# Scale and shift of the second layer's context rows in small pieces inside the first cross-attention's loop, with weights laid over idle operands

**Trace summary.** The page is one execution under the profiler, slowest core; times in us unless marked ns, Lnnn a source line. Parts: engine busy times, 40 slices in busy tenths (PEclk is TensorE's granted clock), DMA queues, the critical chain, the costliest instruction groups (busy, mean ns, idle before and its releaser), DMA issues.

```text
span 319.1 us, 4813 instructions; the slowest of 8 cores (311.6 to 319.1 us)
## 1 busy us (share of the span) xinstructions
PE 274.4 (86%) x1908; PEld 216.8 (68%) x1908; DVE 183.9 (58%) x354; ACT 123.6 (39%) x210; POOL 54.1 (17%) x36
## 2 busy tenths in 40 slices
PE   8569999999899939998869897698988898979975
PEld 8556879999898516665546586598987677744532
DVE  4785988777732498652104388988883054472223
ACT  1248024444867753445103220543556322241110
POOL 0053300000202595005000000614330020000000
PEclk9779999999999987999999997999999999997999
DMA  6992688755041600046899921305110182054940
GB/s 144 273 349 79 152 240 255 229 176 163 3 173 37 228 0 0 2 132 196 297 315 342 316 96 79 99 2 198 37 65 0 28 261 111 5 194 122 297 175 9
DMA packets 8934, 46.89 MB, mean 147 GB/s; under 512 B 1488, under 2 KB 1744, under 8 KB 5840
## 3 DMA queue, kind: packets, MB, share of 16 engines
q1 hardware_dynamic: 8912, 46.59, 46.1%
HBM read 42.32 MB, written 0.07 MB: 133 GB/s over the span
## 4 chain that ended last, share of the span: by engine, by line
PE 58%; DVE 21%; DMA 11%; issue 5%; ACT 4%; SPq 1%; DVEq 0%; ACTq 0%
DMA raw<-in_e 4%; DMA slot<-in_f_h 4%; DMA slot<-in_wk 3%; PE psB L592 3%; DVE workspace L1085 3%; DVE workspace L779 3%; PE psA L1003 3%; PE psA L1197 3%; PE psB L1197 3%; PE psA L74 3%; PE psE L83 2%; PE psF L74 2%; PE psF L76 2%; PE psF L75 2%; PE psE L1453 2%
## 5 line engine op out<-in xcount | busy, mean ns | idle before, releaser
L256 POOL TENSOR_TENSOR pl<-workspace,ph 128x1152 fp32r<-128x1152 f32 x6 | 15.9, 2654 | 69.1 <-ACT ph L250 69.1
L74 PE MATMUL psE<-ctx_hi,ph 128*128 128x258 f32 x68 | 20.0, 294 | 3.2 <-POOL pl L256 1.7
L74 PE MATMUL psF<-ctx_hi,ph 128*128 128x258 f32 x68 | 20.2, 296 | 0.0
L105 PE MATMUL psE<-ident 128*128 128x128 f32 x120 | 18.2, 321 | 1.5 <-POOL ident L371 1.5
L76 PE MATMUL psF<-ctx_hi,pl 128*128 128x258 f32 x68 | 19.3, 283 | 0.0
L76 PE MATMUL psE<-ctx_hi,pl 128*128 128x258 f32 x68 | 19.2, 283 | 0.0
L75 PE MATMUL psF<-ctx_lo,ph 128*128 128x258 f32 x68 | 19.2, 283 | 0.0
L75 PE MATMUL psE<-ctx_lo,ph 128*128 128x258 f32 x68 | 19.2, 282 | 0.0
L1003 PE MATMUL psA<-slot,workspace 128*64 128x256 f32 x128 | 15.1, 383 | 4.5 <-DMA slot<-in_f_h 2.4
L105 PEld LDWEIGHTS psE<-ident 128*128 128x128 f32 x120 | 17.7, 235 | 1.6 <-POOL ident L371 1.5
L243 ACT ACTIVATE turned<-turned 128x1024 f32<-128x1024 f32 x8 | 8.5, 1061 | 24.9 <-DVE turned L457 24.9
(11 more groups left out here) (356 smaller groups left out, 685.8 us busy)
## 6 DMA issues: line engine op xcount, KB each, us to landing
slot<-in_e SPq DMA_DIRECT2D x12, 768.0 KB, 5.2
slot<-in_f_h SPq DMA_DIRECT2D x8, 1024.0 KB, 7.6
workspace<-workspace SPq DMA_DIRECT2D x32, 128.0 KB, 2.5
slot<-in_f_w SPq DMA_DIRECT2D x3, 1024.0 KB, 6.4
slot<-in_wk SPq DMA_DIRECT2D x2, 1024.0 KB, 9.4
slot<-in_wq SPq DMA_DIRECT2D x2, 1024.0 KB, 11.8
slot<-in_wv SPq DMA_DIRECT2D x2, 1024.0 KB, 14.3
slot<-in_wo SPq DMA_DIRECT2D x2, 1024.0 KB, 13.8
```

What stands on the lines that cost most here:

```text
L74: pe.matmul(out, lh, rh, start=start, stop=False)
L105: pe.matmul(bank[:, 0:P], k.ident[:, :], k.ident[:, :], start=True, stop=True)
L256: engine.tensor_tensor(w.pl[e % 2][:, 0:w.tiles, :], pr, w.ph[e % 2][:, 0:w.tiles, :].bitcast(F32), ALU.subtract).then_inc(w.rested, 1)
```

**Timings so far.**

| what | value |
|---|---|
| time, median of 3 runs | 318.58 us (317.6 to 319.57) |
| the profiled execution's own time, and its span | 320.88 us, 319.1 us |
| spans of the 8 cores | 311.6 to 319.1 us |
| busy: PE, PEld, DVE, ACT, POOL | 274.4, 216.8, 183.9, 123.6, 54.1 us |
| chain that ended last: PE, DVE, DMA, issue, ACT | 58%, 21%, 11%, 5%, 4% |
| read from HBM | 42.32 MB |

**Task.**

```python
x = x + L0_xattn(layernorm(x), ctx)             # 16 heads of 64, 1024 context rows, rope on keys, scores clipped at 11
x = x + L0_attn(layernorm(x))                   # differential self-attention over 64 rows, group norm
x = x + L0_ffn(layernorm(x))                    # silu gate, two 1024x1024 layers with gelu, 1024 -> 256
x = x + L1_xattn(ctx, layernorm(x), mask)       # below
x = x + L1_attn(layernorm(x))                   # 8 query heads, one key head
x = x + L1_ffn(layernorm(x))                    # 32 experts, top 8, and a shared one

def L1_xattn(ctx, latents, mask):
    xn = layer_norm(ctx, g_x, b_x)              # (ctx - mean) * rstd * g_x + b_x
    ln = layer_norm(latents, g_l, b_l)
    q = ln @ Wq
    k, v = split(concat([xn, ln]) @ Wkv)        # 1024 + 64 keys, 16 heads of 64
    out = softmax(mask(q @ k.T * 64 ** -0.5)) @ v
    return layer_norm(out @ Wout, g_o, b_o)
```

**Patch.** GpSimd's scale and shift of `raw` become sixteen instructions of 128x256 that follow the low parts of the rows at the start of the first cross-attention's loop, and TensorE then turns rows that are scaled already, so ScalarE copies 128x512 in one instruction where it scaled two halves. The turns and the high and low parts of the turned rows and of the key weights move from the loop's end and the self-attention into the loop's last turns; the causal masks are built ahead of the loop's end. The high and low parts of the rows are made while the second square layer runs. One key unit moves from the feed-forward layer to the self-attention, and the self-attention's unit goes ahead of its norm's transposes. Four named regions (rows, turned rows, probabilities, key weights) serve as places for weights too: four of the eight square weights go over the rows and probabilities of the first cross-attention, and each of the seventeen expert entries has one place, eleven over the regions and six over other buffers (`raw`, `turned`, key slots, a weight slot).

```diff
+    ctx1_gained_pool(pool, k)
+    attn0_masks_pool(pool, k)
...
+        if j == PAIRS - 4:
+            ctx1_weights_scalar(a, k, 0)
         if j == PAIRS - 3:
-            ctx1_weights_scalar(a, k, 0)
+            ctx1_gain_scalar(a, k, 0)
+        if j == PAIRS - 2:
+            ctx1_gain_scalar(a, k, 1)
+            ctx1_weights_scalar(a, k, 1)
     copy_sums(PAIRS - 3)
     weigh_normalise(a, k, w, PAIRS - 2)
     weigh_copy_values(a, k, w, PAIRS - 3, 1, k.psD)
     copy_sums(PAIRS - 2)
-    ctx1_gain_scalar(a, k, 0)
+    ctx1_gain_scalar(a, k, 2)
     weigh_normalise(a, k, w, PAIRS - 1)
     weigh_copy_values(a, k, w, PAIRS - 2, 1, k.psD)
     copy_sums(PAIRS - 1)
     weigh_copy_values(a, k, w, PAIRS - 1, 1, k.psD)
-    ctx1_gain_scalar(a, k, 1)
+    ctx1_gain_scalar(a, k, 3)
...
+        if j >= PAIRS - 3:
+            ctx1_turn_tensor(pe, k, j - PAIRS + 3)
+    ctx1_turn_tensor(pe, k, 3)
...
+        pe.wait_ge(c.shifted, KT)
...
-    for d in range(KD):
-        last = a.activation(k.gainedT[r % 2][:, d, :], ctx1_bank(k, r)[:, d, :], ACT.Identity, scale=k.table("g1")[:, d:d + 1],
-                            bias=k.table("b1")[:, d:d + 1])
-    last.then_inc(c.gained, 1)
+    a.activation(k.gainedT[r % 2], ctx1_bank(k, r), ACT.Copy).then_inc(c.gained, 1)
     a.wait_ge(c.gained, r + 1)
     a.activation(k.hiT[:, :, round_cols(r)], k.gainedT[r % 2], ACT.Copy).then_inc(c.turned_hi, 1)
...
-    a.wait_ge(k.c0.w.summed, PAIRS)
+    a.wait_ge(k.f0.squared, 2)
     a.activation(k.hi[:, 1:K9, 0:D], k.raw[:, :, :], ACT.Copy).then_inc(c.rows_hi, 1)
...
+        if r == 2:
+            ctx1_weights_pool(pool, k, 1)
...
+def ctx1_gained_pool(pool, k):
+    c = k.p1
+    pool.wait_ge(*k.ctx_rows_loaded)
+    pool.wait_ge(k.c0.rows_lo, KT)
+    for u in range(KT):
+        pool.tensor_tensor(k.raw[:, u, :], k.raw[:, u, :], k.ctx_rows[:, 0, :], ALU.mult).then_inc(c.multiplied, 1)
+        pool.wait_ge(c.multiplied, u + 1)
+        pool.tensor_tensor(k.raw[:, u, :], k.raw[:, u, :], k.ctx_rows[:, 1, :], ALU.add).then_inc(c.shifted, 1)
+
+
 def ctx1_rows_pool(pool, k):
     c = k.p1
-    wide = [P, KT, D]
-    pool.wait_ge(k.ctx_rows_loaded, 16)
-    pool.tensor_tensor(k.raw[:, :, :], k.raw[:, :, :], k.ctx_rows[:, 0:1, :].to_broadcast(wide), ALU.mult).then_inc(c.multiplied, 1)
-    pool.wait_ge(c.multiplied, 1)
-    pool.tensor_tensor(k.raw[:, :, :], k.raw[:, :, :], k.ctx_rows[:, 1:2, :].to_broadcast(wide), ALU.add).then_inc(c.shifted, 1)
+    pool.wait_ge(k.f0.squared, 2)
+    pool.memset(k.hi[:, :, D:D + 2].bitcast(F32), 1.0)
+    pool.memset(k.lo[:, :, D:D + 2].bitcast(F32), 0.0).then_inc(k.zeroed, 1)
+    pool.wait_ge(k.zeroed, 2)
+    pool.memset(k.hi[N:P, 0, 0:D].bitcast(F32), 0.0)
+    pool.memset(k.lo[N:P, 0, 0:D].bitcast(F32), 0.0).then_inc(k.zeroed, 1)
+    pool.wait_ge(k.zeroed, 3)
     pool.wait_ge(c.rows_hi, 1)
     pool.tensor_tensor(k.lo[:, 1:K9, 0:D], k.raw[:, :, :], k.hi[:, 1:K9, 0:D].bitcast(F32), ALU.subtract).then_inc(c.rows_lo, 1)
...
+def attn0_masks_pool(pool, k):
+    t = k.a0
...
-    ctx1_gain_scalar(a, k, 2)
-    ctx1_gain_scalar(a, k, 3)
+    keys1_take(a, k, 1)
     a.wait_ge(t.projected, 1)
     a.activation(t.qk, k.psE[:, :], ACT.Copy).then_inc(t.taken, 1)
     a.wait_ge(t.turned, 1)
     a.activation(t.qkT, k.psD[:, :].rearrange("p (c q) -> p c q", c=BLOCKS), ACT.Copy).then_inc(t.turned_copied, 1)
-    ctx1_weights_scalar(a, k, 1)
...
-    ctx1_turn_tensor(pe, k, 2)
-    ctx1_turn_tensor(pe, k, 3)
     keep_clock(pe, k, k.psF, 9)
+    keys1_make(pe, k, 1)
...
-    ctx1_rows_scalar(a, k)
-    keys1_take(a, k, 1)
...
+        if layer == 0:
+            ctx1_rows_scalar(a, k)
...
-                        if layer == 0:
-                            keys1_make(pe, k, 1)
...
+    rows_size, turned_size, probs_size, weights_size = 4 * K9 * (D + 2) + 24, 4 * KD * K9 * P, 4 * K9 * P, 4 * KD * INNER
+    rows_region, turned_region = sc.region("rows_region", 2 * rows_size), sc.region("turned_region", 2 * turned_size)
+    probs_region, weights_region = sc.region("probs_region", 4 * probs_size), sc.region("weights_region", 2 * weights_size)
...
-    h = {(layer, g, part): (f"f0_h{layer + 1}{2 * g + part}", i.f0_h[layer, g, part], (k.f0.squared, 2 * layer + g + 1))
-         for layer in range(2) for g in range(2) for part in range(2)}
-
-
-    slots = [sb(f"slot{u}", [P, SLOT]) for u in range(SLOTS - 1)] + [spare] + [k.raw[:, :, :].rearrange("p k d -> p (k d)")] + [
-        turned[:, :], ws[:, 6 * S:8 * S]]
+    slots = {u: (sb(f"slot_{u}", [P, SLOT]), u) for u in "abcdefg"}
+    slots["h"] = (spare, "h")
+    slots["raw"], slots["turned"] = (k.raw[:, :, :].rearrange("p k d -> p (k d)"), "raw"), (turned[:, :], "turned")
+    for region, of in (("probs", probs_region), ("rows", rows_region)):
+        for n in range(2):
+            slots[f"{region}_h{n}"] = sc.within(of, f"{region}_h{n}", n * 4 * SLOT, [P, SLOT]), f"{region}{n}"
+    for region, of, count in (("turned", turned_region, 3), ("weights", weights_region, 2), ("probs", probs_region, 3),
+                              ("rows", rows_region, 3)):
+        for n in range(count):
+            slots[f"{region}_e{n}"] = sc.within(of, f"{region}_e{n}", n * 4 * EXPERT, [P, EXPERT]), f"{region}{n}"
     scored = lambda chunk: (k.c1.scored, GROUPS9 * (chunk + 1))
+    read0, read1 = (k.c0.w.summed, PAIRS), (k.c1.w.summed, 2 * PAIRS)
+    made = (k.c1.latents_made, 1)
+    h = lambda layer, g, part: (f"f0_h{layer + 1}{2 * g + part}", i.f0_h[layer, g, part])
+    e1 = lambda j: (f"e1_{j}", i.e1[j])
     k.stream = Stream(sc, slots, [
-        ("wk0", i.wk0, (k.c0.wk_lo, 2), 0), ("wq0", i.wq0, (k.q0.projected, 1), 1), ("wv0", i.wv0, (k.c0.w.valued, PAIRS), 2),
-        ("wo0", i.wo0, (k.c0.fold.done, 1), 3), ("wk1", i.wk1, (k.p1.wk_lo, 2), 4), ("a0_qk", i.a0_qk, (k.a0.projected, 1), 5),
-        ("a0_vc", i.a0_vc, (k.a0.fold.done, 2), 6), ("f0_w1", i.f0_w1, (k.f0.upped, 2), 0), ("f0_w2", i.f0_w2, (k.f0.upped, 2), 1),
-        ("keys0", None, scored(0), 7), ("keys1", None, scored(1), 4), ("keys2", None, scored(2), 5), ("keys3", None, scored(3), 8),
-        (*h[0, 0, 0], 2), (*h[0, 0, 1], 3), (*h[0, 1, 0], 6), (*h[0, 1, 1], 0), (*h[1, 0, 0], 1), (*h[1, 0, 1], 2), (*h[1, 1, 0], 3),
-        (*h[1, 1, 1], 6), ("f0_w3", i.f0_w3, (k.f0.fold.done, 3), 0), ("wq1", i.wq1, (k.q1.projected, 2), 1),
-        ("wv1", i.wv1, (k.c1.w.valued, 2 * PAIRS), 2), ("wo1", i.wo1, (k.c1.done, 1), 3), ("a1_wq", i.a1_wq, (k.a1.projected, 1), 6),
-        ("a1_small", i.a1_small, (k.a1.fold.done, 4), 0), ("a1_wo", i.a1_wo, (k.a1.fold.done, 4), 1),
-        ("turned", None, (k.c1.latents_turned, 1), 9), ("rows", None, (k.a1.n.var_ready, k.a1.n.nth), 10),
-        *((f"e1_{j}", i.e1[j], (k.e1.downed, j + 1), (7, 4, 5, 9, 8, 2, 3, 10, 6, 0, 1)[j % 11]) for j in range(COUPLES))])
-    k.keys1 = [slots[(7, 4, 5, 8)[p // 2]][:, p % 2 * S:p % 2 * S + S] for p in range(PAIRS)]
+        ("wk0", i.wk0, "a", None), ("wq0", i.wq0, "b", None), ("wv0", i.wv0, "c", None), ("wo0", i.wo0, "d", None),
+        ("wk1", i.wk1, "e", None), ("a0_qk", i.a0_qk, "f", None), ("a0_vc", i.a0_vc, "g", None),
+        ("f0_w1", i.f0_w1, "a", (k.c0.wk_lo, 2)), ("f0_w2", i.f0_w2, "b", (k.q0.projected, 1)),
+        (*h(0, 0, 0), "probs_h0", read0), (*h(0, 0, 1), "probs_h1", read0), (*h(0, 1, 0), "rows_h0", read0),
+        (*h(0, 1, 1), "rows_h1", read0), (*h(1, 0, 0), "c", (k.c0.w.valued, PAIRS)), (*h(1, 0, 1), "d", (k.c0.fold.done, 1)),
+        (*h(1, 1, 0), "g", (k.a0.fold.done, 2)), (*h(1, 1, 1), "a", (k.f0.upped, 2)), ("f0_w3", i.f0_w3, "b", (k.f0.upped, 2)),
+        ("wq1", i.wq1, "c", (k.f0.squared, 3)), ("wv1", i.wv1, "d", (k.f0.squared, 3)), ("wo1", i.wo1, "g", (k.f0.squared, 4)),
+        ("a1_wq", i.a1_wq, "a", (k.f0.squared, 4)), ("a1_small", i.a1_small, "b", (k.f0.fold.done, 3)),
+        (*e1(0), "turned_e0", made), (*e1(1), "turned_e1", made), (*e1(2), "turned_e2", made), (*e1(3), "weights_e0", made),
+        (*e1(4), "weights_e1", made), ("a1_wo", i.a1_wo, "c", (k.q1.projected, 2)), (*e1(5), "turned", (k.c1.latents_turned, 1)),
+        (*e1(6), "h", scored(0)), (*e1(7), "e", scored(1)), (*e1(8), "f", scored(2)), (*e1(9), "raw", scored(3)),
+        (*e1(10), "probs_e0", read1), (*e1(11), "probs_e1", read1), (*e1(12), "probs_e2", read1), (*e1(13), "rows_e0", read1),
+        (*e1(14), "rows_e1", read1), (*e1(15), "rows_e2", read1), (*e1(16), "d", (k.c1.w.valued, 2 * PAIRS))])
```

More of the change, by code:

```diff
@@ L40 @@
 ROUTED_SCALING = 2.5
-SLOTS = 8
 SLOT = 2048
+EXPERT = 6 * D
 TABLES = (("g0", KD), ("b0", KD), ("g1", KD), ("b1", KD), ("chan", 3), ("lqk", 4 * H // 2), ("heads", 8), ("causal", N),
@@ L112, in __init__ @@
     def __init__(self, sc, slots, entries):
[L113 to L121, removed]
+        sems = {u: sc.sem(f"loaded_{u}") for u in dict.fromkeys(sem for _, sem in slots.values())}
+        self.slots, self.loaded = {u: of for u, (of, _) in slots.items()}, {u: sems[sem] for u, (_, sem) in slots.items()}
```

(71 more changed lines are left out.)

**Predicted.** Bound in turns by TensorE and VectorE's operations between its products, transfers ending waits only in feed-forward layer and experts. Sum: -6.6 - 2.4 - 1.5 - 1.5 + 1.5 + 0.5 = -10.0 us; predicted 308.5 us, 304 to 313 us.

**Outcome.** New time over old: 0.9687, so faster.

The changed kernel takes 308.91 us (median of 4 runs, 308.49 to 309.41) against 318.75 us (median of 4) before: 9.84 us less, a ratio of 0.9687 with a 95% interval of 0.9655 to 0.9718. The profiled execution's cores span 304.2 to 307.2 us, against 311.6 to 319.1 us.

A forecast was written before the change was run, and what follows sets the result against it.

The forecast's parts named there:

- the largest gain: Self-attention: VectorE's four SBUF-only products fall from 9.35 us to 2.8 us once GpSimd is idle there, 6.6 us less.
- the 0.5 us charged for a key unit: Self-attention: the key unit made ahead of the norm's transposes adds 0.5 us.
- The charge on the loop: First cross-attention's loop: sixteen GpSimd pieces, some 10 us, expose two of VectorE's five long operations a turn, adding 1.5 us.
- the slower outcome of 324.5 us: Loop: VectorE sets the pace, twelve SBUF-only operations each stretched by 1.45 us, 17.4 us; slower by over 1%: chance 0.06.
- Its leaving the feed-forward layer: Feed-forward layer: one key unit of about 2.5 us leaves; 1.5 us counted as gain, since it filled a wait.
- 2.4 and 1.5 us: TensorE's waits removed by earlier places: 2.4 us for square weights in the feed-forward layer, 1.5 us for expert weights.

**Why the prediction held, and where its steps did not.**

The prediction, 308.5 us with a range of 304 to 313 us, holds the measured 308.91 us, and its main cause is the measured one: in the self-attention VectorE no longer waits behind large GpSimd instructions. Not every step stands, and the sum is so close partly by luck, as misses cancel.

- **The main cause: VectorE waited out whole GpSimd instructions.** The prediction put the largest gain on four products of VectorE with both inputs in SBUF, which took 9.35 us beside GpSimd's multiplication of all context rows, and gave them 2.8 us without it. They take 2.50 us. With only the scale and shift moved into the loop in pieces (TensorE then turns scaled rows and ScalarE copies them), the kernel took 312.85 us, 5.9 of the 9.84 us. With it put back into the self-attention of the changed kernel, the products took 10.62 us as two instructions and 4.12 us as sixteen. What counts is the length of the GpSimd instruction that runs when VectorE wants to start, not GpSimd's total.
- **The multiplication was not alone.** The prediction named one GpSimd instruction of 4.95 us, which cannot hold four products up for 6.6 us. Ahead of it stood another, the low part of the key weights. In the kernel before, on core 0, that instruction, and the four products by their line (ns, shortest, median, longest):

```profile
111.56 2.91 POOL L688 TENSOR_TENSOR wk_lo<-slot,wk_hi 128x1024 fp32r<-128x1024 f32 x1 [0.47 <-ACT wk_hi L675]
```

```profile
L779 DVE TENSOR_TENSOR workspace<-workspace,tables x4: 678/1964/4976, 110.6 to 114.9; 128x512 f32<-128x512 f32 x4
```

  One product took 4.98 us, behind the multiplication, and one 2.86 us, behind the low part; alone one takes 0.68 us. The change moves both instructions away, so the 6.6 us came out all the same. With the scale and shift moved alone the products still took 4.69 us, one of them behind the low part.
- **What the products freed did not all reach the end, and something else did.** The prediction took the 6.6 us from the products straight to the end. They freed 6.85 us; 1.54 us of it became a wait for TensorE's scores. In return, TensorE no longer stands for 5 us; before, it stood so and then ran 3 us at a granted clock of 0.50, and VectorE waited another 1.12 us for its second scores. The prediction had not read that clock. The self-attention lost 6.2 us, close to the 6.6 us less the 0.5 us charged for a key unit, because the two misses cancel: this is luck.
- **The charge on the loop failed.** The prediction charged 1.5 us for the pieces in the loop. The loop takes 64.3 to 64.4 us with and without them, and on core 0 the first clip behind the last piece starts 20.9 us after the loop's first clip, 21.05 us before the change. VectorE's operations were stretched, the worst by 0.55 us and four of them by 1.5 us in all, but the operations after them had waited 0.4 to 1.3 us for TensorE and now waited less. The step that failed is taking a stretch for a delay. The size of the stretch was misread too: the addition that took 2.67 us for 1.21 us, from which the slower outcome of 324.5 us was priced, had waited for what was left of a GpSimd instruction of 2.38 us, and a piece of 0.74 us has less to leave. As two instructions of 128x2048 the same work did cost 4.2 to 5.7 us there, so the smallness of the pieces was needed.
- **The key unit was priced too low where it went and too high where it left.** The unit ahead of the self-attention's norm was charged 0.5 us: VectorE's copy of the turned norm moved by 0.8 us, and the other unit, made ahead of the scores, cost the 1.54 us above, for which the prediction had no term. Its leaving the feed-forward layer was counted as 1.5 us; with the unit put back the layer grew by 0.8 us and the self-attention fell by 1.4 us. That move was a loss of 0.6 us. The whole kernel then took 307.0 to 307.6 us, 1.3 to 1.9 us less; what goes beyond the 0.6 us stands among the experts, where on two of eight cores of the changed kernel TensorE's granted clock fell to 0.50 (36.3 us for the stage) and with the unit put back on none (34.7 us). Whether the unit has to do with that clock is not shown.
- **The weights' waits were those of one core.** The prediction took 2.4 and 1.5 us from the slowest core. Before, the eight cores waited 0.4 to 2.4 us for square weights and 0 to 1.7 us for experts. In the changed kernel no core waits for either. With its loads released as late as before the kernel took 310.72 us: the feed-forward layer grew by 1.0 to 2.9 us on every core, and early loads are worth 1.8 us to the whole, not 3.9 us. Among the experts the slowest core gained 2.2 us, where 1.7 us of waits for transfers had stood; the other 0.5 us was not traced to a cause.

Of the 9.84 us, 5.9 us go to the scale and shift alone and 1.8 us to the early loads, both from later runs than the 9.84 us, of kernels whose runs spread over 2.3 and 3.5 us. If they add, the 2.1 us left belong to the rest (the key weights' and rows' parts made at other times, less the key unit's loss), which was not separated further.

**What to carry to other kernels.**

In this kernel a GpSimd instruction on SBUF data cost VectorE what was left of it when VectorE's next operation with two SBUF inputs was ready (4.3 us of a 4.95 us multiplication): cut such an instruction to a length that VectorE's idle time takes up, and place it where VectorE mostly reads PSUM. After removing one wait, look for what the next engine does in that time: work that filled the gap (here a key unit, 1.54 us) becomes the new wait. Take a saving on transfers from all cores, not from the slowest alone.

**What the runs showed of the hardware.**

- VectorE's operations with both inputs in SBUF and GpSimd's instructions on SBUF took turns by whole instructions. In the loop with pieces the wait goes both ways. GpSimd's pieces and VectorE's addition of the changed kernel, core 0:

```profile
40.95 0.74 POOL L713 TENSOR_TENSOR raw<-raw,ctx_rows 128x256 f32<-128x256 f32 x1 [5.97 <-DMA ctx_rows<-in_ctx_rows]
41.77 1.59 POOL L715 TENSOR_TENSOR raw<-raw,ctx_rows 128x256 f32<-128x256 f32 x1
```

```profile
41.13 1.64 DVE L453 TENSOR_TENSOR workspace<-workspace 128x1024 f32<-128x1024 f32 x1
```

  The addition, 1.22 us by itself, ends 1.1 us after the first piece, and the second piece, 0.73 us by itself, ends 0.6 us after the addition. The Trainium skill says on the page "GPSIMD Engine Reference", section "Key points", that GpSimd shares its SBUF interfaces with VectorE, with contention for VectorE's instructions that have two SBUF inputs. The traces agree: such an operation took 5.34 us instead of 1.22 us when it began 0.3 us after a GpSimd instruction of 4.57 us, and one with an input in PSUM took 1.21 us beside one of 5.33 us.
- TensorE's granted clock fell to 0.50, the 1.2 GHz level, while it stood for 5 us in the kernel before. With the scale and shift in pieces in the self-attention it was busy for 3.0 of 5 us on one core and fell to 0.50 behind that, and busy for 3.2 of 5 us on another and stayed at 1.00; the same self-attention took 2.8 us longer on the first. Among the experts of one execution of the changed kernel it fell to 0.50 on two of eight cores, which took 36.3 us for the stage where the others took 34.7 us. Nothing in these runs shows what decides between the cores.
